# Expert stage: VectorE's plan of the seven small groups is made in three parts, each at the end of its work for one of the first three groups

## What was changed

The plan of the small groups, one function before and called ahead of VectorE's work for group 0, becomes three functions. They are called at the end of VectorE's work for groups 0, 1 and 2. For this all engines that use `run_groups` have the first three groups written out; the loop of pairs has 13 turns instead of 14 and begins at group 3.

```diff
@@ -46,6 +46,7 @@
 HALVES = UNITS - 2 * FULL
 GROUPS = FULL + HALVES
 assert HALVES >= E - 1
+PLANNING = 3

 ROW_W, ROW_ID = D, D + E
 ROW = D + E + 1
@@ -418,12 +419,13 @@

         def run_groups(eng, body):

-            body(0, 0)
-            pairs = (FULL - 3) // 2
+            for g in range(PLANNING):
+                body(g, g % 2)
+            pairs = (FULL - 2 - PLANNING) // 2
             with eng.Fori(0, pairs) as i:
-                body(i * 2 + 1, 1)
-                body(i * 2 + 2, 0)
-            for g in range(1 + 2 * pairs, GROUPS):
+                body(i * 2 + PLANNING, 1)
+                body(i * 2 + PLANNING + 1, 0)
+            for g in range(PLANNING + 2 * pairs, GROUPS):
                 body(g, g % 2)

         def on_pair(j):
@@ -1225,7 +1227,11 @@

             units, twice, left, half_ends = (half_units[:, n] for n in range(4))

-            def plan_halves():
+            at_half = numbers[:, 0:HALVES, :]
+            past_h, next_h, base_h = (half_past[:, n] for n in range(3))
+            expert, row, real, weights_of, landed = (half_plan[:, n] for n in range(5))
+
+            def count_halves():

                 half(v.tensor_scalar(units, n_slots, 1.0 / UNIT, 63.5 / UNIT, ALU.mult, ALU.add))
                 half(v.tensor_scalar(units, units, MAGIC, None, ALU.add))
@@ -1238,9 +1244,9 @@
                 half(v.tensor_tensor_scan(half_ends, ones, left, 0.0, ALU.mult, ALU.add))
                 half(v.tensor_tensor(left, left, half_ends, ALU.subtract))
                 half(v.tensor_tensor(left, left, twice, ALU.add))
-                at_half = numbers[:, 0:HALVES, :]
-                past_h, next_h, base_h = (half_past[:, n] for n in range(3))
-                expert, row, real, weights_of, landed = (half_plan[:, n] for n in range(5))
+
+            def place_halves():
+
                 half(v.tensor_tensor(past_h, at_half, half_ends.unsqueeze(1).broadcast_to([P, HALVES, E]), ALU.is_ge))
                 v.memset(next_h[:, :, 0:1], 1.0)
                 half(v.tensor_copy(next_h[:, :, 1:E], past_h[:, :, 0:E - 1]))
@@ -1249,6 +1255,9 @@
                 half(v.tensor_reduce(row, base_h, AX_X, ALU.add))
                 half(v.tensor_reduce(expert, past_h, AX_X, ALU.add))
                 half(v.tensor_tensor(row, row, at_half[:, :, 0], ALU.add))
+
+            def list_halves():
+
                 half(v.tensor_scalar(real, expert, float(E), float(UNIT), ALU.is_lt, ALU.mult))
                 half(v.tensor_tensor(row, row, real, ALU.mult))
                 half(v.scalar_tensor_tensor(row, expert, float(REGION), row, ALU.mult, ALU.add))
@@ -1319,8 +1328,8 @@
                     hidden(g, 2)
                     hidden(g, 3)
                     x_lower(g + 1)
-
-            plan_halves()
+                    if isinstance(g, int) and g < PLANNING:
+                        (count_halves, place_halves, list_halves)[g]()

             after_attention(dve)
             dve.sem_inc(dve_passed, 1)
```

## The computation

```python
def _L1_ffn_ref(x, router_w, w_fc, w_proj):
    E, K = (8, 2)
    flat_x = x.reshape(b * s, d)
    router_probs = jax.nn.softmax(flat_x @ router_w, axis=-1)
    topk_w, topk_idx = jax.lax.top_k(router_probs, K)
    topk_w = topk_w / jnp.sum(topk_w, axis=-1, keepdims=True)
    combine = jnp.sum(jax.nn.one_hot(topk_idx, E) * topk_w[..., None], axis=1)
    out = jnp.zeros_like(flat_x)
    for e in range(E):
        h = jax.nn.gelu(flat_x @ w_fc[e], approximate=False)
        out = out + combine[:, e:e + 1] * (h @ w_proj[e])
    return out.reshape(b, s, d)
...
t = t + _L1_ffn_ref(_ln_t(t), router_w, w_fc, w_proj)
```

## Baseline

| what | value |
|---|---|
| median of 3 runs | 710.0 us (709.88 to 711.06) |
| the profiled execution's own time | 711.79 us |
| its span | 709.6 us |
| TensorE (PE) busy | 630.8 us, 89% |
| VectorE (DVE) busy | 502.1 us, 71% |
| GpSimd (POOL) busy | 421.2 us, 59% |
| ScalarE (ACT) busy | 404.6 us, 57% |

### Its profile

How to read it: one execution, slowest core, us unless ns; L and a number is a source line. 1 busy time by engine, 2 the same in 40 slices (tenths; PEclk the granted TensorE clock), 3 DMA queues, 4 the chain that set the end, 5 groups by cost and what they waited for, 6 DMA issues and landing times. The chain is left out here.

```text
span 709.6 us, 15894 instructions
## 1 busy us (share of the span) xinstructions
PE 630.8 (89%) x4828; PEld 604.5 (85%) x4828; DVE 502.1 (71%) x1249; ACT 404.6 (57%) x696; POOL 421.2 (59%) x333
## 2 busy tenths in 40 slices
PE   0497999999982099999999999999999999999993
PEld 0385888888872099999999999999999999999993
DVE  8754577778857478676868787777777777856661
ACT  1803666666640336565656565657565656556661
POOL 5002225777657246757676767676767676777773
PEclk9997999999975579999999999999999999999998
DMA  9804771222223523643131313132222222222111
GB/s 344 283 1 134 270 251 68 93 92 93 92 92 108 176 75 107 178 148 60 30 60 30 60 30 56 34 55 36 53 38 52 38 49 42 43 34 39 32 23 15
DMA packets 37591, 62.35 MB, mean 88 GB/s; under 512 B 3696, under 2 KB 32944, under 8 KB 36400
## 3 DMA queue, kind: packets, MB, share of 16 engines
q0 software_dynamic: 13296, 18.00, 13.9%
q1 hardware_dynamic: 14816, 34.52, 13.7%
q10 hardware_dynamic: 9440, 9.36, 5.3%
HBM read 36.98 MB, written 24.89 MB: 87 GB/s over the span
## 5 line engine op out<-in xcount | busy, mean ns | idle before, releaser
L611 POOL TENSOR_TENSOR pj_lo<-w_ffn,pj_hi 128x1024 fp32r<-128x1024 f32 x78 | 190.2, 2444 | 115.1 <-ACT pj_hi L655 101.4
L1269 DVE TENSOR_TENSOR fc_lo<-w_ffn,fc_hi 128x1024 fp32r<-128x1024 f32 x78 | 115.1, 1509 | 81.8 <-ACT fc_hi L655 81.8
L600 POOL DMA_INDIRECT out<-y,add_id x71 | 112.6, 1586 | 42.9 <-issue 42.9
L655 ACT ACTIVATE pj_hi<-w_ffn 128x1024 fp32r x78 | 82.6, 1060 | 90.9 <-PE psO L1584 76.5
L655 ACT ACTIVATE fc_hi<-w_ffn 128x1024 fp32r x78 | 79.0, 1052 | 38.0 <-issue 38.0
L1584 PE MATMUL psP<-pj_hi,h_hi 128*128 128x256 f32 x312 | 91.9, 295 | 2.5 <-DVE h_lo L1269 2.5
L1584 PE MATMUL psP<-pj_hi,h_lo 128*128 128x256 f32 x312 | 88.3, 283 | 0.0
L1584 PE MATMUL psP<-pj_lo,h_hi 128*128 128x256 f32 x312 | 88.2, 283 | 0.0
L1567 PE MATMUL psT<-x_hi,fc_hi 128*128 128x256 f32 (+1 forms) x312 | 63.1, 284 | 15.1 <-DVE x_lo L1269 15.1
L563 POOL DMA_INDIRECT slots<-rows,slot x64 | 63.5, 992 | 19.8 <-issue 15.9
L1584 PE MATMUL psO<-pj_hi,h_lo 128*128 128x256 f32 x256 | 72.4, 283 | 0.0
(11 more groups left out here) (284 smaller groups left out, 1621.3 us busy)
## 6 DMA issues: line engine op xcount, KB each, us to landing
w_ffn<-in_w_ffn SPq DMA_DIRECT2D x8, 2048.0 KB, 8.2
xg<-slots ACTq DMA_DIRECT2D x31, 265.0 KB
xc<-in_x_ch SPq DMA_DIRECT2D x4, 1024.0 KB, 8.3
out<-x SPq DMA_DIRECT2D x16, 256.0 KB
x<-in_x_tok SPq DMA_DIRECT2D x1, 3072.0 KB, 24.7
slots<-fill SPq DMA_DIRECT2D x9, 265.0 KB, 2.5
out<-y,add_id POOLq DMA_INDIRECT x71, 4.0
w_in<-in_w_in SPq DMA_DIRECT2D x1, 1024.0 KB, 13.4
```

Source lines behind the costliest of these rows:

```text
L600: nc.gpsimd.indirect_dma_start(out_d, bass.IndirectOffsetOnAxis(ap=add_id[:, s:s + 1], axis=0), y[:, s, :], None, compute_op=ALU.add).then ...
L611: nc.gpsimd.tensor_tensor(pj_lo[:, 4 * a:4 * a + 4, :], w_ffn[:, bass.ds(e, 1), (2 + a) * DFF:(3 + a) * DFF].rearrange("p a (c d) -> p (a ...
L655: nc.scalar.activation(out, src, ACT.Copy, **kw).then_inc(done, 1)
L1269: v.tensor_tensor(out, whole, upper.bitcast(F32), ALU.subtract).then_inc(done, 1)
```

## Timing with the edit

New time over old: 1.0197, so slower.

The changed kernel is slower: 724.0 us (median of 10 runs, 719.63 to 728.21) against 709.95 us (10 runs, 709.51 to 711.99), a ratio of 1.0197 with a 95% interval of 1.0168 to 1.0225. The forecast was 704.4 us. The changed kernel's runs also lie 8.6 us apart, those of the kernel before 2.5 us. The profiled execution took 722.22 us, with a span of 720.5 us against 709.6.

What follows compares the result with a forecast made beforehand. The prediction took TensorE to bound the expert stage from group 0 on, so time won at the seam before it stays won; with the added parts in idle time, 710.0 - 5.6 = 704.4 us, between 702.6 and 707.4 us.

Steps and rivals of the forecast that it cites:

- The plan lies on the path to TensorE's first matmul: Seam before the expert stage: without the plan, 9.1 us, TensorE would start at about 243.3 instead of 249.76, 6.5 us earlier.
- The idle stretch of 2.56 us inside the plan: In VectorE's plan before group 0: an idle stretch put down to "remote", 2.56 us, taken to stay.
- The first down matmuls are bound by GpSimd's pj_lo: Group 0: first pj_lo doesn't wait for the plan, so down matmuls start at 253.1 at the earliest against 258.68, 5.6 us earlier.
- The three parts fill idle time of VectorE: Behind x_lo of groups 0, 1, 2: parts of about 2.2, 1.6, 2.2 us fit VectorE's 8.7 us of fc_hi waits.
- The strongest way to a slower time is the straight code: Two more written-out groups and longer start: fetching stops TensorE, 7.7 us lost against 5.6 won, about 712 us; slower: chance 0.07.

## Looking back

### Why the prediction was wrong

The change was forecast at 704.4 us, 5.6 us faster than the kernel before, and came out at 724.0 us, 14 us slower.

- **The plan lies on the path to TensorE's first matmul, and without it TensorE starts 6.5 us earlier.** Right, and a little more: 7.96 us in the profiled execution. The idle stretch of 2.56 us inside the plan, which was expected to stay, did not: VectorE reached slot_w at 238.61, not at 240.1, and three other kernels with the plan in front made it in 6.1 us without any such stretch. Over the profiled executions TensorE's first up matmul came at 249.08 to 251.09 us in four kernels with the plan in front and at 241.80 to 244.04 us in four without it.
- **The first down matmuls are bound by GpSimd's pj_lo and come 5.6 us earlier, which is then kept.** Their start came 5.88 us earlier, at 252.80, but not for that reason: the first pj_lo had ended at 251.58, and TensorE had stopped for 2.82 us until 252.03, for the load of group 1. The number came out near by luck. The clock was at 0.50 for the next 2.3 us, and group 1 began only 4.80 us earlier, 3.45 us in the run with GpSimd's work cut short in groups 1 to 3. This term was too large by 0.8 to 2.2 us.
- **The three parts fill idle time of VectorE, since it waits 8.7 us for fc_hi right behind those places.** This is the step that failed, and it is the main cause of the outcome. The idle time was there, but GpSimd starts its pj_lo (the lower part of the projection weights, 2.4 us on data in SBUF) in it, and the plan instruction that VectorE began next was held until that ended. A plan instruction of 0.17 us that began during a pj_lo lasted until its end, 2.28 us in the first part and 2.70 us in the third; fc_lo then came late enough to be held by the next pj_lo (4.57 and 4.14 us instead of 2.36), and TensorE stopped for 2.19 us in group 1 and 3.32 us in group 3. Behind both stops its granted clock was 0.58 and 0.50 over the next 3.7 and 3.8 us. The two groups lasted 3.91 and 6.13 us longer. With pj_lo cut to 4 of 256 columns in groups 1 to 3, and only GpSimd's loop begun later for it, all this was gone and the kernel took 713.45 us instead of 724.0. With the same plan instructions in seven pieces, each behind the end of a pj_lo, it took 710.37 us. Work counted against idle time has to be checked against what the other engine does in that idle time, not only against its length.
- **That the two engines hold each other up could be read from the trace of the kernel before**: there VectorE's first fc_lo (the lower part of the up weights) for group 1 and the first pj_lo started 0.05 us apart, at 249.62 and 249.67, and took 4.54 us (two instructions) and 3.41 us where 2.36 and 2.40 are usual. The prediction had the 3.41 us among the lines it was worked out from and took it for a plain duration. The Trainium skill states the rule on its page "SBUF — State Buffer", in "Who interferes with whom": VectorE and GpSimd share a pair of SBUF ports, a VectorE instruction in a two-port mode contends for it with GpSimd, one with two SBUF inputs does so with a GpSimd instruction that reads SBUF, and the one that issues first has it for its whole instruction. The traces agree: tensor_tensor on SBUF (2.70 us), tensor_scalar (2.28 us) and copy (2.78 us) were held to the end of pj_lo, while an h_hi cast out of PSUM took its usual 0.68 us at 309.98 in the changed kernel, inside a pj_lo that ran from 309.16 to 311.57.
- **The strongest way to a slower time is the straight code, with a stop of TensorE in each of two more groups, and about 712 us.** It costs time, but not in that way. With the straight code alone, the plan left where it was, the kernel took 717.31 us, 6.6 more than before. But no added group had such a stop. In the profiled execution of that run an add into `out`, issued across the start of a weights' load, landed after 10.4 us instead of about 4 and held up group 3 by 2.2 us; and small shifts near the end turned fc_lo's lead of 0.09 us on pj_lo into a lag of 0.20 us. The same meeting in the last group struck the change too, where the clock fell to 0.64 behind TensorE's wait of 2.01 us; with the straight code alone the wait was the same, the clock stayed at 1.00, and the last group took only 0.5 us more to the end. Cutting the last pj_lo short as well took the kernel from 713.45 to 707.36 us, of which 1.5 us are the cut's own worth in the kernel before. The profiled execution with the straight code alone explains 4.0 of its 6.6 us; where the slower runs lost the rest no trace shows.

What stays open: why the clock fell behind the stop of 2.01 us in the changed kernel's last group and not behind the same stop with the straight code alone; and why straight code of the first groups shifts groups 34 to 37 by up to 0.29 us each. There ScalarE begins its fc_hi 0.29 us later behind its gelu; a wait for its instructions would fit, but was not tried. That the late add comes from the weights' load rests on three traces where the two overlapped and it landed after 9.4 to 10.5 us, and on five where they did not and every add looked at landed within 5.4 us; no run moved the load. And one profile of the change does not show which of these events made its slower runs slow.

### What to carry to other kernels

Idle time of VectorE is not free time when GpSimd computes on SBUF in it: look up, instruction by instruction, what GpSimd does in the gap, and put small chained work behind the end of a long GpSimd instruction, in pieces that fit. When two engines that exclude each other start within a few tenths of a microsecond, the order can be worth most of the longer instruction (2.0 of 2.4 us here, and several more where TensorE's clock then fell), and an edit far away can turn it. A held instruction looks busy, so search for instructions of one form with an odd length, not for waits.

### What the runs showed of the hardware

- A VectorE instruction of 0.17 us on 128x8 numbers in SBUF takes 2.28 us when it begins 0.18 us behind a GpSimd tensor_tensor of 2.42 us, and ends with it; the profile counts that time as busy. The order decides: fc_lo 0.09 us ahead of pj_lo took 1.21 us, 0.20 us behind it 3.25 us.
- Stops of TensorE of 2.19 and 3.32 us in a stage that had run at a granted clock of 1.00 (2.4 GHz) were followed by a clock of 0.58 and 0.50 (1.2 GHz for most of it) over the next 3.7 and 3.8 us. The stop of 3.32 us cost 6.13 in all. Stops of about 2 us went either way: behind 2.01 us in the changed kernel's last group the clock was 0.64 over 5 us, behind 2.01 and 1.97 us with the straight code alone and 1.92 us with the plan in seven pieces it stayed at 1.00.
- An indirect add that usually lands after 4 us took 9.4, 10.4 and 10.5 us in the three traces where a 2 MB load began before it was fully issued.
- Writing out the code of two more groups, with the same work in the same order, made four runs spread over 6.4 us (713.98 to 720.41), where 15 of the kernel before spread over 3.9 us (709.05 to 712.96).
